# Conditioned S5 block on one core: Lambda's three vectors by one transpose, the transpose of w behind a product, and the shift of w on VectorE

## The edit

Lambda's three vectors lie on three partitions instead of one, Lam_re is loaded by ScalarE's queue ahead of the condition in place of SyncE's, and one transpose with one VectorE copy brings all three to the partitions, once all three have landed; before, log_step went ahead by a matmul of its own. Of the three filler matmuls behind it one is left. `cT_in_psum`'s matmul goes ahead of `state_carried(0)`. In VectorE's order, `shift_direct_w(1)` goes behind `state(2, 1)` and half of the statistics of chunk 4, and `scale_w` goes behind the second `state` in all iterations. GpSimd's `shift_w` is gone; VectorE adds the shift right behind the scaling. ScalarE does `gelu(1, i)` ahead of `norm2(i + 1)` in all iterations (before: up to i = 3). TensorE does `feed_forward(2, i)` ahead of `turn_w(i + 1)` in all iterations (before: for i = 2 alone).

```diff
--- before.py
+++ after.py
@@ -99,7 +99,7 @@
         gate_ff = sb("gate_ff", [NB, D])
 
 
-        lam_rows = sb("lam_rows", [1, 3, 4, P])
+        lam_rows = sb("lam_rows", [3, 4, P])
         lam = sb("lam", [128, 3])
         series_even = sb("series_even", [128, 4])
         series_odd = sb("series_odd", [128, 4])
@@ -161,8 +161,7 @@
 
 
         x_landed = [sem(f"x_landed{c}") for c in range(NC)]
-        log_step_landed, lam_landed, b_landed, c_landed = (sem("log_step_landed"), sem("lam_landed"), sem("b_landed"),
-                                                           sem("c_landed"))
+        lam_landed, b_landed, c_landed = sem("lam_landed"), sem("b_landed"), sem("c_landed")
         cond_landed, wmod_a_landed, wmod_landed = sem("cond_landed"), sem("wmod_a_landed"), sem("wmod_landed")
         wc_landed, bm_landed, bc_landed, d_landed = sem("wc_landed"), sem("bm_landed"), sem("bc_landed"), sem("d_landed")
         w1_landed, w2_landed, b1_landed, b2_landed = (sem("w1_landed"), sem("w2_landed"), sem("b1_landed"),
@@ -217,6 +216,9 @@
         def steps(ap):
             return ap.rearrange("p (s d) -> p s d", s=STEPS)
 
+        def lam_row(source):
+            return source.rearrange("(o g p) -> o g p", o=1, g=1).broadcast_to([1, 4, P])
+
         block = ctx.enter_context(nc.Block())
 
         @block.sync
@@ -225,13 +227,8 @@
                 sp.dma_start(x_sb[:, c, :], x[:, c * STEPS:(c + 1) * STEPS, :].rearrange("b s d -> b (s d)")) \
                   .then_inc(x_landed[c], 16)
 
-            def load_lam(source, k, landed):
-                sp.dma_start(lam_rows[:, k, :, :], source.rearrange("(o g p) -> o g p", o=1, g=1)
-                             .broadcast_to([1, 4, P])).then_inc(landed, 16)
-
-            load_lam(log_step, 2, log_step_landed)
-            load_lam(Lam_im, 1, lam_landed)
-            load_lam(Lam_re, 0, lam_landed)
+            for k, source in ((2, log_step), (1, Lam_im)):
+                sp.dma_start(lam_rows[k:k + 1, :, :], lam_row(source)).then_inc(lam_landed, 16)
             load_x(0)
             sp.dma_start(wmod[:, 2 * D:6 * D], Wm[:, 2 * D:6 * D]).then_inc(wmod_landed, 16)
             sp.dma_start(b_parts[0:P, :], B_re).then_inc(b_landed, 16)
@@ -346,13 +343,6 @@
                 pool.tensor_tensor(shift2a[:, :], shift_c[:, :], scale_ff[:, :], ALU.mult).then_inc(table_chain, 1)
                 pool.wait_ge(table_chain, 1)
                 pool.tensor_tensor(shift2[:, :], shift_ff[:, :], shift2a[:, :], ALU.add).then_inc(modulation2_ready, 1)
-
-            def shift_w(c):
-                if c >= RING:
-                    pool.wait_ge(w_in_psum, c - RING + 1)
-                pool.wait_ge(w_part_ready, c + 1)
-                pool.tensor_tensor(steps(w[:, c % RING, :]), steps(w_part[:, c % RING, :]), over_steps(shift2), ALU.add) \
-                    .then_inc(w_ready, 1)
 
             def skip_tables():
                 pool.wait_ge(skip_parts_ready, 1)
@@ -408,8 +398,6 @@
                 if i >= 2 and i + 2 < NC:
                     scale_skip(i + 2)
                     add_skip(i + 2)
-                if i + 1 < NC - 1:
-                    shift_w(i + 1)
                 if i + 3 < NC:
                     shift_x(i + 3)
                 if i + 4 < NC:
@@ -466,7 +454,7 @@
             ins.then_inc(signs_ready, 1)
 
             dve.wait_ge(lam_in_psum, 1)
-            link(dve.tensor_copy(lam[:, 2:3], p_t1[:, 2:3]))
+            link(dve.tensor_copy(lam[:, :], p_t1[:, 0:3]))
             lam_re, lam_im, log_dt = (lam[:, k:k + 1] for k in range(3))
 
             clamped, shifted, whole, f1, f, power = (cell() for _ in range(6))
@@ -485,8 +473,6 @@
             raw_stats_of(0, 0, [0])
             dve.wait_ge(chain, count["chain"])
             note(dve.scalar_tensor_tensor(s1, s2[:, 1:2], f4, s2[:, 0:1], ALU.mult, ALU.add))
-            dve.wait_ge(lam_in_psum, 2)
-            note(dve.tensor_copy(lam[:, 0:2], p_t2[:, 0:2]))
             dt, theta, decay_log, sq_im, norm2, inv_norm2 = (cell() for _ in range(6))
             raw_stats_of(0, 0, [1])
             dve.wait_ge(chain, count["chain"])
@@ -619,6 +605,11 @@
                     dve.wait_ge(w_ready, c - RING + 1)
                 dve.tensor_tensor(steps(w_part[:, s, :]), steps(n2[:, s, :]), over_steps(scale2), ALU.mult) \
                    .then_inc(w_part_ready, 1)
+                if c >= RING:
+                    dve.wait_ge(w_in_psum, c - RING + 1)
+                dve.wait_ge(w_part_ready, c + 1)
+                dve.tensor_tensor(steps(w[:, s, :]), steps(w_part[:, s, :]), over_steps(shift2), ALU.add) \
+                   .then_inc(w_ready, 1)
 
             def scale_direct_w(c):
                 s = c % RING
@@ -715,8 +706,9 @@
             mean2(1)
             state(2, 0)
             scale_direct_w(1)
+            state(2, 1)
+            raw_stats_of(0, 4, [0, 1])
             shift_direct_w(1)
-            state(2, 1)
             scale_input(3)
             low_w1()
             low_v(1)
@@ -724,7 +716,7 @@
             add_state(2)
             raw2(2)
             mean2(2)
-            raw1(4)
+            raw_stats_of(0, 4, [2, 3])
             mean1(4)
             state(3, 0)
             for i in range(1, NC):
@@ -738,11 +730,9 @@
                     raw1(i + 4)
                 if i >= 2 and i + 2 < NC:
                     state(i + 2, 0)
-                if i + 1 < NC - 1 and i not in (2, 3):
-                    scale_w(i + 1)
                 if i >= 2 and i + 2 < NC:
                     state(i + 2, 1)
-                if i in (2, 3):
+                if i + 1 < NC - 1:
                     scale_w(i + 1)
                 if i + 4 < NC:
                     mean1(i + 4)
@@ -759,6 +749,7 @@
 
         @block.scalar
         def _(act):
+            act.dma_start(lam_rows[0:1, :, :], lam_row(Lam_re)).then_inc(lam_landed, 16)
             act.dma_start(cond_sb[:, :], cond).then_inc(cond_landed, 16)
             act.dma_start(wmod[:, 0:2 * D], Wm[:, 0:2 * D]).then_inc(wmod_a_landed, 16)
             act.wait_ge(rows_zeroed, 1)
@@ -856,12 +847,9 @@
             high_v(1)
             for i in range(1, NC):
                 gelu(0, i)
-                if i <= 3:
-                    gelu(1, i)
+                gelu(1, i)
                 if i + 1 < NC - 1:
                     norm2(i + 1)
-                if i >= 4:
-                    gelu(1, i)
                 if i + 3 < NC:
                     norm1(i + 3)
                 gelu(2, i)
@@ -1033,15 +1021,9 @@
             pe.wait_ge(ident_ready, 1)
             pe.wait_ge(cond_landed, 16)
             turn(p_b[:, 0:NB], cond_sb[:, :], NB).then_inc(condT_in_psum, 1)
-            pe.wait_ge(log_step_landed, 16)
-            pe.matmul(p_t1[:, 2:3], lam_rows[:, 2, :, :].rearrange("o g p -> o (g p)"), ones[0:1, 0:1],
-                      start=True, stop=True).then_inc(lam_in_psum, 1)
-            warm(p_c, 3)
-            pe.wait_ge(lam_landed, 32)
-            for k in range(2):
-                last = pe.matmul(p_t2[:, k:k + 1], lam_rows[:, k, :, :].rearrange("o g p -> o (g p)"),
-                                 ones[0:1, 0:1], start=True, stop=True)
-            last.then_inc(lam_in_psum, 1)
+            pe.wait_ge(lam_landed, 3 * 16)
+            turn(p_t1[:, 0:3], lam_rows[:, :, :].rearrange("k g p -> k (g p)"), 3).then_inc(lam_in_psum, 1)
+            warm(p_c, 1)
             pe.wait_ge(condT_ready, 1)
             pe.wait_ge(wmod_a_landed, 16)
             modulation_by_feature(p_y[0][:, 0:NB], 0)
@@ -1068,11 +1050,11 @@
             pe.wait_ge(bT_ready, 3)
             pe.matmul(p_h[0][:, 0:NB], bT[:, :], shift1T[:, :], start=False, stop=True).then_inc(shift_state_in_psum, 1)
             state_inputs(0)
-            state_carried(0)
             pe.wait_ge(cT_plain_ready, 1)
             pe.wait_ge(q_table_ready, 1)
             pe.matmul(p_y[0][:, 2 * D:3 * D], q_table[:, :, :].rearrange("k g p -> k (g p)"), cT[:, :],
                       start=True, stop=True).then_inc(cT_in_psum, 1)
+            state_carried(0)
             early_skip(0, [1, 2, 3])
             state_outputs(0)
             modulation(p_y[1][:, 0:2 * D], 0, 2 * D, bm_landed)
@@ -1120,12 +1102,8 @@
                     state_outputs(i + 2)
                 hidden(2, i)
                 hidden(3, i)
-                if i == 2:
-                    feed_forward(2, i)
-                    turn_w(i + 1)
-                else:
-                    turn_w(i + 1)
-                    feed_forward(2, i)
+                feed_forward(2, i)
+                turn_w(i + 1)
                 if i + 3 < NC:
                     turn_n(i + 3)
                 feed_forward(3, i)
```

## The computation

```python
def _ln(x):
    m = x.mean(-1, keepdims=True); v = x.var(-1, keepdims=True)
    return (x - m) * jax.lax.rsqrt(v + 1e-05)
# y: (B=128, L=32, D=128) f32, t: (128, 128); P = 32, hidden width 512
mod = t @ Wm + bm
shift_a, scale_a, gate_a, shift_ff, scale_ff, gate_ff = jnp.split(mod, 6, axis=-1)
y_mod = _ln(y) * (1 + scale_a[:, None]) + shift_a[:, None]
# _s5: Lam = Lam_re + 1j*Lam_im; Lam_bar = exp(Lam * exp(log_step))
#      B_bar = ((Lam_bar - 1) / Lam)[:, None] * (B_re + 1j*B_im)
#      state[l] = Lam_bar * state[l-1] + B_bar @ y_mod[l]      (complex, P states, scanned over L)
#      a_y[l] = 2 * real(C @ state[l]) + D_diag * y_mod[l]
y = y + gate_a[:, None] * a_y
scale_c, shift_c = jnp.split(t @ Wc + bc, 2, axis=-1)
y_norm = _ln(y) * (1 + scale_c[:, None]) + shift_c[:, None]
y_mod = y_norm * (1 + scale_ff[:, None]) + shift_ff[:, None]
h = gelu(y_mod @ W1 + b1)                       # tanh form
out = y + gate_ff[:, None] * (h @ W2 + b2)
```

## Baseline

| what | value |
|---|---|
| time, median of 3 runs (lowest, highest) | 106.27 us (104.92, 107.07) |
| profiled execution: its own time / its span | 104.86 us / 103.1 us |
| TensorE matmul busy | 97.5 us (95%) |
| VectorE busy | 77.2 us (75%) |
| GpSimd busy | 65.0 us (63%) |
| ScalarE busy | 54.4 us (53%) |
| chain that ended last, by engine | PE 53%, POOL 20%, DVE 11%, ACT 6% |
| granted TensorE clock | full in all 40 slices |

### Profiler output for the unedited kernel

One profiled execution on the slowest core, in us unless ns is written; L12 is line 12 of the kernel. 1 busy time (PEld: TensorE's weight loads), 2 busy tenths in 40 slices (PEclk: granted clock), 3 DMA queues, 4 the chain that ended last, 5 costly groups with the idle time before them and its releaser, 6 DMA issues.

```text
span 103.1 us, 2061 instructions
## 1 busy us (share of the span) xinstructions
PE 97.5 (95%) x667; PEld 84.1 (82%) x667; DVE 77.2 (75%) x301; ACT 54.4 (53%) x121; POOL 65.0 (63%) x118
## 2 busy tenths in 40 slices
PE   5999899999999999979999999998999999999990
PEld 5887488986777989678978897987898989888880
DVE  5299987998997999999495968957695489807072
ACT  0604927992565252873955495459537352373600
POOL 2975497648594998799979887896959604000000
PEclk9999999999999999999999999999999999999999
DMA  1678980000000000200200020011001100020202
GB/s 31 142 230 244 283 327 20 6 3 3 0 0 0 0 6 3 102 0 0 102 0 6 0 102 0 0 42 66 0 0 56 45 0 0 10 102 0 102 25 76
DMA packets 4537, 5.51 MB, mean 53 GB/s; under 512 B 872, under 2 KB 2350, under 8 KB 4527
## 3 DMA queue, kind: packets, MB, share of 16 engines
q1 hardware_dynamic: 4108, 5.18, 15.3%
q10 hardware_dynamic: 290, 0.20, 0.7%
q0 software_dynamic: 128, 0.00, 0.1%
HBM read 3.29 MB, written 2.10 MB: 52 GB/s over the span
## 4 chain that ended last, share of the span: by engine, by line
PE 53%; POOL 20%; DVE 11%; ACT 6%; DMA 3%; issue 3%; SPq 2%; POOLq 0%; DVEq 0%; ACTq 0%
PE p_y L1026 17%; POOL rstd L286 6%; PE p_t L875 5%; PE p_h L991 5%; PE p_h L995 4%; PE p_h L992 4%; DMA x_sb<-in_x_dram 3%; ACT n L784 3%; POOL x_shifted L301 3%; POOL w L354 2%; POOL skip L318 2%; POOL skip_part L309 2%; PE p_bc L926 2%; PE p_bc L911 2%; DVE raw_stats L446 2%
## 5 line engine op out<-in xcount | busy, mean ns | idle before, releaser
L799 ACT ACTIVATE h<-p_h,b_col 128x512 f32<-128x512 f32 x32 | 21.6, 686 | 26.7 <-PE p_h L995 23.5
L1026 PE MATMUL p_y<-w_sb,h 128*128 128x128 f32 x232 | 30.8, 277 | 0.4 <-ACT h L799 0.3
L1026 PEld LDWEIGHTS p_y<-w_sb,h 128*128 128x128 f32 x232 | 28.2, 192 | 1.6 <-ACT h L799 1.3
L286 POOL TENSOR_TENSOR rstd<-var_eps,minus_half 128x4 f32<-128x4 f32 x16 | 16.7, 1045 | 0.2
L774 ACT ACTIVATE n<-x_sb,norm_bias,rstd 128x128 f32<-128x128 f32 x32 | 13.2, 488 | 1.6 <-POOL norm_bias L291 1.6
L991 PE MATMUL p_h<-v_hi,w_lo 128*128 128x512 f32 x28 | 12.3, 440 | 0.0
L992 PE MATMUL p_h<-v_hi,w_hi 128*128 128x512 f32 x28 | 11.0, 394 | 0.0
L995 PE MATMUL p_h<-v_lo,w_hi 128*128 128x512 f32 x28 | 11.0, 394 | 0.0
L784 ACT ACTIVATE n<-y,norm_bias,rstd 128x128 f32<-128x128 f32 x20 | 8.2, 483 | 2.3 <-POOL norm_bias L291 2.3
L280 POOL TENSOR_SCALAR var_eps<-mean_var 128x4 f32<-128x4 f32 x16 | 3.7, 232 | 8.5 <-DVE mean_var L453 7.8
L318 POOL TENSOR_TENSOR skip<-skip_part,x_shifted 128x512 f32<-128x512 f32 x6 | 7.6, 1271 | 2.1 <-DVE w L644 1.3
(11 more groups left out here) (223 smaller groups left out, 201.2 us busy)
## 6 DMA issues: line engine op xcount, KB each, us to landing
x_sb<-in_x_dram SPq DMA_DIRECT2D x8, 256.0 KB, 5.4
out_dram<-y SPq DMA_DIRECT2D x7, 256.0 KB, 2.0
w_sb<-in_L_cond_W_dram SPq DMA_DIRECT2D x2, 256.0 KB, 4.9
wmod<-in_L_cond_Wm_dram SPq DMA_DIRECT2D x1, 256.0 KB, 3.6
out_dram<-y SPq DMA_DIRECT2D x4, 64.0 KB, 1.6
wmod<-in_L_cond_Wm_dram ACTq DMA_DIRECT2D x1, 128.0 KB, 2.3
wmod<-in_L_cond_Wc_dram SPq DMA_DIRECT2D x1, 128.0 KB, 3.9
cond_sb<-in_cond_dram ACTq DMA_DIRECT2D x1, 64.0 KB, 1.9
```

The lines of the kernel that those rows point to most:

```text
L286: pool.tensor_tensor(rstd[k][:, c, :], var_eps[k][:, c, :], minus_half[:, :], ALU.pow) \
L799: nc.scalar.activation(h[:, c % 2, f, :], p_h[f % 2][:, :], ACT.Gelu_apprx_tanh, bias=b1_col[:, f:f + 1]).then_inc(h_ready, 1)
L1026: ins = pe.matmul(ff_bank[:, j * D:(j + 1) * D], h[:, c % 2, f, j * NB:(j + 1) * NB], w2_sb[:, f, :], start=False, stop=ends)
```

## Timing with the edit

New time over old: 1.0307, so slower.

| | before | changed |
|---|---|---|
| time, median | 106.06 us (104.92 to 107.07) | 108.92 us (108.86 to 108.99) |
| ratio, 95% interval | | 1.0307 [1.0223, 1.0391] |
| profiled execution: time / span | 104.86 / 103.1 us | 108.99 / 107.2 us |
| VectorE, GpSimd busy | 77.2, 65.0 us | 82.4, 59.8 us |
| TensorE matmul busy | 97.5 us | 99.4 us |

The change made the kernel slower, by 2.86 us between the medians. An execution more than 1.5% above the fastest of its kernel counts as slow and is left out of the ratios, here the one of 107.07 us, without which the median of before is 105.85 us and the difference 3.07 us. The two profiled executions lie 4.1 us apart, because the one of before belongs to its fastest.

A forecast was written before the change was run, and what follows sets the result against it. TensorE was taken to bound the kernel; the start, TensorE's new order and ScalarE's GELU order summed to about +1.1 us, cut to +0.5 us for earlier statistics, giving 106.8 us, range 105.0 to 108.2.

The forecast's parts named there:

- the sum was cut: Whole kernel: terms sum to about +1.1 us, taken as +0.5 us because ScalarE and VectorE may hand some back.
- The start: Before the loop: Lambda's chain waits for the vector loaded second, +0.2 us; swap with the matmul of C saves 0.1 us.
- its three terms: TensorE's new order: +0.2 us in iteration 1, +1.0 us in iterations 3 to 6, +0.2 us for later v_lo.
- In iterations 3 to 6 TensorE waits about 0.25 us for GELU each, +1.0 us.: Iterations 3 to 6: with the product first, TensorE waits about 0.25 us for GELU in each, +1.0 us.
- About +0.2 us in iteration 1: Iteration 1: the 0.76 us wait for shifted w goes, but the product needs GELU's third tile, about +0.2 us.
- v_lo, the remainder of the transposed w, comes later in the last two iterations, +0.2 us.: Last two iterations: v_lo also comes later under TensorE's product-first order, +0.2 us.
- VectorE, loaded with the shift, brings v_lo late by 0.4 us in five iterations: Loop, strongest way to slower: 0.4 us in five iterations, full sum and later start, 109.0 us; slower by over 2%: 0.11.
- GELU's second tile ahead of the normalisation takes the wait in iteration 4 away, -0.4 us.: Iteration 4: ScalarE's new order removes a 0.29 us wait and the start-up behind it, -0.4 us.

## Looking back

### Why the prediction was wrong

The prediction was 106.8 us (105.0 to 108.2), within 2% of before; the changed kernel took 108.92 us against 106.06, a ratio of 1.031 (1.022 to 1.039). Two steps failed, and the sum was cut besides. The start was put at +0.1 us, with no cost for what stood on ScalarE's queue behind the load of Lam_re, and that load cost 1.48 us. TensorE's new order was put at +1.4 us in its three terms, and it cost 2.18 us.

**The main cause.** TensorE now does the third W2 product ahead of the transpose of w in every iteration with such a transpose (before, in iteration 2 alone), and that product needs a GELU tile that is not ready. That order alone, put into the kernel before, cost 2.18 us (108.01 against 105.83 us); taken out of the changed kernel it gave back 1.87 us (107.05 us). The transpose needed nothing from GELU and had covered the wait: TensorE's weight loads waited 1.3 us in all for GELU before and 4.7 us after.

**The second cause.** Lam_re is now loaded by ScalarE's queue ahead of the condition, on which the whole modulation depends. Put back on SyncE's queue, the changed kernel took 107.44 us, 1.48 us less. With both put back it took 105.72 us, a ratio of 1.0001 [0.9957, 1.0045] to the kernel before: between the medians the rest of the change is worth nothing together, though its loop, from iteration 1 to the end, stays 0.65 us longer than that of before (67.37 against 66.72 us).

Step by step:

- *In iterations 3 to 6 TensorE waits about 0.25 us for GELU each, +1.0 us.* The mechanism was right and the term too small: about 0.35 us an iteration. Iteration 5, where nothing else waits, grew from 9.26 to 9.59 us, and to 9.65 us with the order alone in the kernel before. The prediction counted the time until the GELU tile is ready and left out that the first product behind a wait is itself longer (the group of eight took 1.16 us against 1.06).
- *About +0.2 us in iteration 1, where the wait for w goes and one for GELU comes.* It was 0.46 us: the wait of 0.76 us for w became one of 1.29 us for GELU's third tile. Nor would the wait for w have gone: with the old order put back, w, which VectorE took 1.66 us to shift there, came so late that TensorE waited 1.17 us for it, and the iteration still lasted 11.04 us against 10.74.
- *v_lo, the remainder of the transposed w, comes later in the last two iterations, +0.2 us.* It was about 0.7 us, taken as the growth of 0.73 us in iteration 6 less 0.35 for GELU, and 0.33 us in iteration 7: v_lo is made behind the transpose, so moving the transpose back by a product moves v_lo too. In iterations 6 and 7 the weight load waited 0.5 us each for it, with the shift on either engine.
- *VectorE, loaded with the shift, brings v_lo late by 0.4 us in five iterations* stood only in the sentence on how it could end slower, at 109.0 us. It happened in two iterations alone, 2 and 3, where TensorE's loads of weights waited 0.50 and 0.28 us for v_lo. In the iteration ahead of each, VectorE's scaling and shift of w, which take 0.7 us apiece by themselves, took 0.73 and 1.65 us, then 1.79 and 0.69, while GpSimd worked on a tile of its own; behind 0.68 and 1.59 us, and behind 1.73 and 0.69, in iterations 4 and 5, no wait showed. Putting the shift back on GpSimd gave 0.51 us (108.41 us). So it is chance that 109.0 us lies near the measured time; the full sum of 1.1 us with five times 0.4 would also have given 109.4 us from the 106.27 known then, and 109.0 comes out only from the sum cut to 0.5.
- *GELU's second tile ahead of the normalisation takes the wait in iteration 4 away, -0.4 us.* The wait went, and iteration 4 became 0.20 us shorter in spite of a new one for the third tile. But this does not show ScalarE's order at work: with TensorE's new order alone and ScalarE's old one that wait went too, and the iteration became 0.12 us shorter. Where TensorE's order was put back and all else left changed, it became 0.30 us shorter (9.90 against 10.20), with other changes in it too, so the size of the term stays open.
- *The start: +0.2 us less 0.1, through VectorE's work on Lambda.* Here the step was wrong in kind. It followed Lambda and x and did not ask what else stood on the queue that Lam_re was moved to. The issue of Lam_re took 1.28 us there against 0.57 on SyncE's queue, the condition's issue moved from 0.79 to 2.11 and that of the first weights from 1.21 to 2.54. These weights then took 4.3 us to land instead of 2.3, and the first modulation waited for them until 6.98 us. Between the two profiles iteration 1 started 1.64 us later. The transpose that waits for all three vectors cost nothing: with Lam_re back on SyncE's queue VectorE started at 4.30 us, against 4.38 before.
- *The sum of 1.1 us was cut to 0.5, as ScalarE and VectorE might hand back some of it.* No row stood for that, and nothing came back: the loop alone grew by 2.46 us.

What stays open: how the 1.48 us of the late load divide between the later issue of the weights, their longer landing and TensorE's slow matmuls behind them. More filler matmuls in the waits of the start (109.19 us) did not tell, as the fillers held up the modulation themselves. An order that keeps Lam_re on ScalarE's queue behind the condition and its weights was not tried, and the swap with the matmul of C and the new orders of VectorE and ScalarE were not run by themselves.

### What to carry to other kernels

On an engine that bounds the kernel, an operation that needs nothing new is the cover for another engine's latency: before moving a product ahead of it, compare the end of the product's input with the start of the slot, and follow what hangs on the operation moved back (here v_lo). When a small load changes queue, read what stands behind it there; a load of 0.5 KB ahead of the condition cost 1.48 us here, while the one transpose that it served let VectorE start 0.08 us earlier at best (4.30 against 4.38 us). Separate a start that varies from a loop that does not before two profiles are subtracted.

### What the runs showed of the hardware

Transfers on one queue are issued in turn (in the changed kernel Lam_re at 0.79 us for 1.28 us, the condition behind it at 2.11), and a small one can be dear: the 0.5 KB of Lam_re took 0.57 us to issue as the third on SyncE's queue and 1.28 us as the first on ScalarE's (1.46 us in three other runs with that load there). Being first explains little of this: the first of the same size on SyncE's queue took 0.74 us. The 128 KB of weights behind it took 4.3 us from issue to landing instead of 2.3. Before, they were issued at 1.21 us, ahead of two loads of 256 KB on SyncE's queue (2.84 and 3.33 us); now, at 2.54 us, between the two (2.23 and 2.70 us). The Trainium skill, page "DMA: Bandwidth & Descriptors", section "Issuing engines are not separate DMA queues", says that transfers of all issuing engines run on the same 16 DMA engines; the longer landing agrees with it.

TensorE's matmuls ran at two speeds at the start while the granted clock of the records read 1.00 throughout. They are slow from the first one on, ten in 2.50 us in the kernel before and in the changed one, and differ in when they become fast. In the kernel before, the first modulation, at 6.38 us, is fast (0.49 us for a pair of 128 columns, against 0.77 us in the changed kernel). In the changed kernel, where TensorE also stood idle for 1.04 and 0.97 us, the long durations last until about 11.6 us, in these stretches too (busy us and count of PE, PEld, DVE, ACT, POOL, then the granted clock, the DMA share and GB/s):

```profile
7.00:8.80 1.80, 1.80 (x8) 1.80 (x9) 1.74 (x15) 0.00 (x0) 0.67 (x2) 1.00 0.93 258
8.80:10.00 1.20, 1.20 (x4) 0.69 (x3) 1.09 (x12) 0.73 (x3) 0.63 (x3) 1.00 0.96 318
```

A busy share of 100% at a clock of 1.00 hides it; the duration of equal shapes shows it (384 columns: 1.49 us here, 0.81 us before). The Trainium skill, page "TensorE: Matmul & The Clock Gate", section "Part 1: The HAM clock gate (the "warmup" mystery)", names 1.2 and 2.4 GHz as the two levels; the factor of nearly two agrees with it. The Trainium skill, the same page, section "Seeing it yourself", warns that clock events in traces of this chip have been seen to be unreliable; the 1.00 beside the long durations agrees with it.

The same front of the program does not always start alike. In the run of the kernel before with TensorE's new order alone, whose start is unchanged and where no data came late, TensorE's rows first differ by a slow group of four that took 1.01 us instead of 0.60; the modulation came at 6.78 us with long matmuls, and iteration 1 started at 37.60 us instead of 36.38:

```profile
5.84 1.01 PE L1042 MATMUL p_t<-ones,lam_rows 1*128 1x1 f32 x4
...
6.78 0.80 PE L887 MATMUL p_y<-condT,wmod 128*128 128x128 f32 x2
...
8.65 1.49 PE L882 MATMUL p_h<-wmod,condT 128*128 128x384 f32 x2
```

A shorter slow stretch cost nothing: in the two runs with Lam_re back on SyncE's queue, whose starts are the same program, the first pair of 384 columns took 0.91 and 1.45 us, and iteration 1 started at 36.21 and 36.23 us. Late starts like that at 37.60 us fit the spread of the kernel before (104.92 to 107.07 us), though only its fastest was profiled; the changed kernel spread by 0.13 us in four runs. If that is the reason, a part of the 1.64 us by which iteration 1 starts later between the two profiles belongs to the one fast start of before, and not to the late load.
